# Self attention stage: other places in a step for the gated copies and for one value mixing

## What was changed

Both bundles of ScalarE ("mask" of row tiles 0 and 2) and the gated copy of row tile 1 on VectorE go to the end of the third quarter, behind the queries. Before, tile 0 stood in the second quarter behind the turn back, tile 1 in the third, tile 2 at the end of the fourth. The five value mixings for the next step, before three in the first quarter and two in the fourth, are now two in the first, one at the end of the third and two in the fourth. The amount of work of every engine is the same.

```diff
@@ def self_plan
             for d in range(parts):
                 put(front, s, d, *maxima[2 * d:2 * d + 2])
-            for d, mixes in ((0, (0, 1, 2)), (3, (3, 4))):
-                put(late if d else before, s, d, *[("vmix", s + 1, e) for e in mixes])
+            for d, mixes in ((0, (0, 1)), (2, (2,)), (3, (3, 4))):
+                put(before if d == 0 else late, s, d, *[("vmix", s + 1, e) for e in mixes])
         if s + 2 < steps:
             put(tail, s, 0, ("K", s + 2))
             put(tail, s, 2, ("q", s + 2))
         if s:
             front[s * parts].insert(0, ("recip", s - 1))
-            put(tail, s, 1, ("back", s - 1), ("mask", s - 1, 0))
-            put(tail, s, 2, ("mask", s - 1, 1))
-            put(late, s, 3, ("mask", s - 1, 2))
+            put(tail, s, 1, ("back", s - 1))
+            put(late, s, 2, ("mask", s - 1, 1), ("mask", s - 1, 0), ("mask", s - 1, 2))
         if s > 1:
             put(late, s, 0, ("mask", s - 2, 3))
```

## The computation

```python
def _L1_ffn_ref(x, Wq, Wk, Ws, Wd, Wv, Wo):
    ...
    q = (x @ Wq).reshape(b, t, h, dh).transpose(0, 2, 1, 3)
    k = (x @ Wk).reshape(b, t, h, dh).transpose(0, 2, 1, 3)
    gl_v = (x @ Ws).reshape(b, t, h, e)
    wv = _topk_mask(gl_v, SEL) * jax.nn.sigmoid(gl_v)
    xv = jnp.einsum('btd,edk->btek', x, Wv)
    v = jnp.einsum('bthe,btek->bhtk', wv, xv)
    scores = jnp.einsum('bhid,bhjd->bhij', q * scale, k)
    probs = jax.nn.softmax(scores, axis=-1)
    attn = jnp.einsum('bhij,bhjd->bihd', probs, v)
    gl_o = (x @ Wd).reshape(b, t, h, e)
    mask_o = _topk_mask(gl_o, SEL)
    out = jnp.einsum('bthe,bthk,ekd->btd', mask_o, attn, Wo)
    return out
...
x = x + _L1_ffn_ref(_layernorm(x, axis=-1), ...)
```

## Where the time went without the edit

| | before |
|---|---|
| time, median of 3 runs | 2502.98 us (2502.49 to 2504.49) |
| time of the profiled execution | 2505.09 us |
| span of the profiled execution | 2503.3 us |
| TensorE (PE) busy | 2331.0 us, 93% |
| VectorE (DVE) busy | 1675.0 us, 67% |
| ScalarE (ACT) busy | 1189.4 us, 48% |
| GpSimd (POOL) busy | 922.8 us, 37% |
| from 2170 to 2300 us of the span: PE, DVE, ACT busy | 114.19, 103.57, 61.69 us of 130 |
| granted TensorE clock in the same stretch, share of full speed | 0.85 |

### Profiler output for the unedited kernel

The page is one execution under the profiler, slowest core; times in us unless marked ns, Lnnn a source line. Parts: engine busy times, 40 slices in busy tenths (PEclk is TensorE's granted clock), DMA queues, the critical chain, the costliest instruction groups (busy, mean ns, idle before and its releaser), DMA issues. The chain is left out here.

```text
span 2503.3 us, 35267 instructions
## 1 busy us (share of the span) xinstructions
PE 2331.0 (93%) x13184; PEld 1499.1 (60%) x13184; DVE 1675.0 (67%) x2846; ACT 1189.4 (48%) x1896; POOL 922.8 (37%) x535
## 2 busy tenths in 40 slices
PE   4999999999999889799999999999999868889897
PEld 3555665655665578565566556655655456556665
DVE  4998798799888666545544554455455447878794
ACT  4666456456555320245543554455345413444454
POOL 3522222222122010176765775666567611001010
PEclk9999999999999989799999999999999977888887
DMA  4000000100010031300000000000000010000000
GB/s 114 20 1 26 18 1 1 43 1 1 1 60 1 2 88 43 86 13 1 1 26 18 1 1 26 18 1 1 1 26 1 1 54 9 1 1 26 18 1 26
DMA packets 62650, 48.65 MB, mean 19 GB/s; under 512 B 12242, under 2 KB 61970, under 8 KB 62482
## 3 DMA queue, kind: packets, MB, share of 16 engines
q1 hardware_dynamic: 62484, 46.40, 6.1%
HBM read 38.01 MB, written 8.39 MB: 19 GB/s over the span
## 5 line engine op out<-in xcount | busy, mean ns | idle before, releaser
L437 POOL TENSOR_TENSOR cross_acc_pool<-cross_acc_pool,cross_probs 128x1024 f32<-128x1024 f32 x186 | 443.6, 2385 | 44.5 <-ACT cross_probs L541 24.1
L660 DVE TENSOR_REDUCE cross_part<-cross_ring 128x1 f32<-128x512 f32 x512 | 324.1, 684 | 140.1 <-PE cross_ring L812 140.0
L423 POOL TENSOR_TENSOR latent_KR<-latent_rot 128x256 f32<-128x256 f32 x128 | 172.7, 1349 | 562.2 <-DVE latent_rot L654 562.2
L541 ACT ACTIVATE cross_probs<-cross_scores 128x1024 f32<-128x1024 f32 x256 | 250.0, 1025 | 101.9 <-PE cross_scores L845 99.6
L541 ACT ACTIVATE latent_probs<-latent_scores 128x1024 f32<-128x1024 f32 x256 | 247.2, 1017 | 74.9 <-PE latent_scores L841 74.9
L688 DVE TENSOR_TENSOR latent_acc_dve<-latent_acc_dve,latent_probs 128x1024 f32<-128x1024 f32 x192 | 258.9, 1349 | 10.4 <-DVE latent_acc_dve L688 0.5
L861 PE MATMUL latent_outT<-latent_probs,latent_VN 128*64 128x512 f32 x1024 | 247.9, 605 | 4.0 <-DVE latent_probs L675 3.9
L861 PE MATMUL cross_outT<-cross_probs,cross_VN 128*64 128x512 f32 x1024 | 248.0, 605 | 0.0
L675 DVE TENSOR_SCALAR latent_probs<-latent_probs 128x2048 f32<-128x2048 f32 x128 | 157.9, 1234 | 25.3 <-ACT latent_probs L541 25.3
L1152 POOL TENSOR_TENSOR self_acc_pool<-self_probs 128x1024 f32<-128x1024 f32 x16 | 39.3, 2456 | 350.0 <-ACT self_probs L1214 350.0
L733 PE MATMUL latent_ring<-latent_WH,latent_CTH 128*128 128x256 f32 x512 | 156.2, 305 | 1.1 <-DVE latent_newt L709 1.1
(11 more groups left out here) (303 smaller groups left out, 5606.3 us busy)
## 6 DMA issues: line engine op xcount, KB each, us to landing
C<-in_ctx_dram SPq DMA_DIRECT2D x8, 1024.0 KB, 6.9
XN<-x_after SPq DMA_DIRECT2D x12, 512.0 KB, 4.5
x_after<-X SPq DMA_DIRECT2D x10, 512.0 KB, 2.9
X<-x_after SPq DMA_DIRECT2D x10, 512.0 KB, 4.0
XN<-in_x_dram SPq DMA_DIRECT2D x4, 512.0 KB, 3.9
WRAW<-in_L_xattn_Wq_dram SPq DMA_DIRECT2D x16, 128.0 KB, 2.6
WRAW<-in_L_xattn_Wkv_dram SPq DMA_DIRECT2D x16, 128.0 KB, 2.6
X<-in_x_dram SPq DMA_DIRECT2D x4, 512.0 KB, 3.8
```

The lines of the kernel that those rows point to most:

```text
L423: nc.gpsimd.tensor_tensor(KR[:, 2 * t:2 * t + 2, :], rot1s[n % 2][:, :, :], rot2s[n % 2][:, :, :], ALU.add)\
L437: nc.gpsimd.tensor_tensor(acc_pool[:, :, :], first[:, :, :], probs[g % PROBS][:, :, :], ALU.add)\
L541: nc.scalar.activation(probs[g % PROBS][:, :, :], scores[g % 2][:, :, :], ACT.Exp, scale=SCALE)\
L660: nc.vector.reduce_max(part[:, qt, h, i:i + 1], bank[:, :], AX.X).then_inc(taken, 1)
```

## Forecast, written ahead of the run

TensorE sets the pace in the self attention, with stops for late ScalarE or VectorE work. 2503 - 14 (waits) + 10 (mixing) = 2499 us, less 2 us for the clock: 2497 us, range 2486 to 2508 us.

## Timing with the edit

About level: a run takes 0.31% less time than it did.

The changed kernel takes 2496.81 us (median of 11 runs, 2489.72 to 2499.95) beside 2503.51 us of the kernel before in the same series (11 runs): ratio 0.9969, 95% interval 0.996 to 0.9978, so 6.7 us or 0.27% faster. The profiled execution took 2491.03 us, one of the quicker ones; the one of before took 2505.09 us. So the traces differ by 14 us, the medians by 6.7.

The account below looks back on a forecast made before the run.

Parts of the forecast that it names:

- The bundle ahead of the turned copies: Self attention: ScalarE's 2.49 us of gated copies for row tile 0 delays TensorE; moving it takes 14 us off the path.
- the bundle leaving the end of the step: ScalarE, end of each step: this bundle was hidden behind the scores, so moving it gives nothing.
- the term of the clock: TensorE behind its stops: shorter stops let it run longer at its higher granted clock, estimated at 2 us.
- The six waits: TensorE behind ScalarE's bundle: three for turned rows, 2.5 us off each; three for the turned mixture, 2.3 us off each.
- The mixing that moved: VectorE: 1.4 us leaves the first quarter, only lengthening idle time, and lands in the third, putting back 10 us.
- seven waits for the reciprocal: TensorE waits 7 times for VectorE's reciprocal; the mixing landing ahead of it costs seven times 1.4 us, 10 us.
- other steps absorb it: In the steps without those seven waits, VectorE waits for the totals and absorbs the moved mixing.
- The other side: Mixing shows in nearly all 16 steps, 22 us, copies give only 7 us: 2518 us at worst; slower by over 0.2%, chance 0.23.

## Looking back

### Why the prediction was right, and where its sizes were off

**The main cause.** The kernel is 6.7 us faster because two effects nearly cancel. Moving the gated copies alone gave 2484.24 us beside 2503.9 us, a gain of 20 us: a bundle of 2.49 us no longer stands on ScalarE ahead of the copies that TensorE waits for. Moving the value mixing alone gave 2513.85 us, a loss of 10 us, since VectorE then reaches the reciprocal, the maxima and the shifts of the third and fourth quarter later; on top of the moved copies it costs 12.6 us (2496.81 less 2484.24 us). The prediction had these two effects in the right places, as 16 us of gain and 10 us of loss. That its sum, 2497 us, came within 0.2 us of the measured time is luck: the gain was under-sized by 4 us and the loss by 3.

**The bundle ahead of the turned copies: right.** The prediction said that TensorE's waits behind ScalarE's bundle for row tile 0 are the gain, and that the bundle leaving the end of the step gives nothing. With the bundle of tile 0 moved (and the VectorE copy of tile 1) the kernel took 2484.99 us; with that of tile 2 in its place, 2505.05 us. Copies moved only in the second and third pair of each sequence, where turned rows or a turned mixture pass through ScalarE, gave 2484.01 us; moved only in the other two pairs, 2504.1 us.

**Its size: too small, since the term of the clock was.** The forecast took off 14 us of waiting and 2 us for the clock, and 20 us came. In the 15 steps between the first and the last copy of the shifts, the kernel with the copies alone had 10.3 us less idle time of TensorE and 7.2 us less busy time, at a granted clock of 0.85 beside 0.83 of full speed. The six waits themselves fell as forecast (for the turned rows 9.7 to 2.2 us; for the turned mixture 7.2 us to none), but 5.1 us came back as waits for the queries' low half (10.1 to 15.2 us) and 2.5 us as waits of the turns for a maximum (1.2 to 3.7 us), while those for the reciprocal fell by 2.8 us (11.8 to 9.0 us). So idle time was over-sized by some 4 us and the clock under-sized by 5 us. The clock belongs to the gain. At one stop of 3.24 us behind a bundle it fell from 2.4 to 1.2 GHz and stayed there for about 10 us; in the changed kernel, where this stop is 0.71 us, the low stretch began behind two later stops and lasted 3.4 us.

**The mixing that moved: right in direction and size, the path wider than said.** The prediction said that the first quarter had nothing to gain, since VectorE waits there for the keys' high half. That idle time went from 22.5 to 42.2 us: what the mixing left there was spent waiting. It priced the third quarter at seven waits for the reciprocal, 10 us, and 10 us were measured alone, 12.6 us with the copies moved. But the waits for the reciprocal carry only part: with the copies moved, they rose from 9.0 to 16.0 us of 9.5 us more idle time; the rest lies mostly at maxima (0.5 to 3.2 us) and shifts (1.0 to 2.5 us). Moved alone, the mixing also cost 6.0 us of busy time, the clock falling from 0.83 to 0.81, which the forecast had not priced; on top of the copies the traces show no such cost (353.3 and 353.0 us busy), and the 9.2 us by which their 15 steps differ are less than the 12.6 us between the medians.

**That other steps absorb it: borne out in part.** With the mixing moved in the steps of the second pair alone, on top of the copies, the kernel took 2485.77 us beside 2484.24 us, inside the spread, and in the traces the 15 steps were not longer (395.3 us beside 395.7). In the traces the steps of the second pair took 117.5 us before and 116.9 us with the mixing alone (from copy of shifts to copy of shifts), those of the first and third pair 221.3 and 236.7 us; but with the copies moved and the mixing in every step the second pair's rose too, from 109.7 to 112.5 us. That the moved copies had used the slack there is a guess, against which the kernel with the mixing in this pair alone speaks: there the pair's steps took 107.2 us.

**The other side.** The prediction's way to a slower kernel, the mixing showing in nearly all steps, did not occur with one mixing. It does with two: with a second one in the third quarter the kernel took 2524.76 us, 28 us more than with one. TensorE then waited 13.1 us, beside 2.5 us, for the negated maxima. Their slack was going already: the product that reads them started right behind them (0.1 us) at 1 of 16 places with no mixing in the third quarter, at 3 with one and at 9 with two. TensorE's busy time rose as well, by 11.7 us in the 15 steps.

**What it left on the table.** The copies without the mixing are the better change. Giving VectorE's copy of tile 1 to ScalarE as a third bundle, except in the last step of all, gave 2478.81 us, 27.1 us under the kernel before in its series. With the third bundle in the last step too it was 2484.03 us, and TensorE waited 12.1 us for the last mixing instead of 9.7 us; the intervals of these two and of the copies alone overlap, so the order of the three isn't settled.

### What to carry to other kernels

Price a moved item at both ends separately: in the place that it leaves, by what the engine will do with the freed time (here VectorE only waited 20 us longer for ScalarE), and in the place where it lands, by all who read that engine next, since slack is spent only once: here one more item cost 12.6 us and the next one 28 us. Run the halves of a combined reordering alone; here one gave 20 us and the other took 10 to 13 of them, which the sum of 6.7 us doesn't show. And look at where an item runs beside GpSimd before moving it there.

### What the runs showed of the hardware

A VectorE addition with both inputs in SBUF, 0.69 us by itself, took 2.77 us when GpSimd's 2.56 us addition had started 0.33 us before it. It ended 0.54 us behind GpSimd's (2227.82 beside 2227.28 us in the trace). With the last mixing put behind the reciprocal and the first two maxima, this happened in each of the 15 steps (3 times to the multiplication ahead of the addition), and VectorE's busy time there was 20 us longer for the same work; when GpSimd's sum was made to start behind the third mixing and a gated copy was put later, the time fell from 2494.52 to 2482.59 us and the mean of the additions from 1082 to 692 ns. VectorE's maxima, which read PSUM, never took over 0.69 us in any of these traces. The Trainium skill, "SBUF — State Buffer", section "SBUF: two separate sides", calls the port pair that the two engines share an exclusive lock, taken for a whole instruction by whichever starts first; a VectorE operation with two SBUF inputs is among those that take part, against a GpSimd operation that reads SBUF. The trace agrees with this rule: the addition stood still until GpSimd was about done and then ran for 0.54 us more, near its own 0.69 us within the profile's looseness for GpSimd's ends.

The granted clock fell within a long stop of TensorE and came back only well behind it. In the kernel before it went from 2.4 to 1.2 GHz inside a stop of 3.24 us and was back about 10 us after its fall; products for the turned rows that start 0.23 us apart in the changed kernel started 0.43 us apart there. The same products of 15 steps took 366.5 us of busy time at a mean of 0.81 of full speed, 360.6 us at 0.83, 353.3 us at 0.85 and 344.7 us at 0.87. It is no accident of single traces: over all executions the mean clock of the whole span was 0.954 with the copies alone, 0.949 to 0.950 in the kernel before and 0.947 with the mixing alone.

How much of an edit's effect comes by the clock varied from all to nothing. It was 7.2 of 17.5 us with the copies moved, 6.0 of 13.3 us with the mixing moved, none of 9.2 us with the mixing on top of the copies, and all of 7.8 us with the third bundle on ScalarE. Nor did the clock follow the sum of the idle time: with two mixings moved TensorE stood still for 71.4 us and had 0.82, with one and the copies left in place 60.0 us and 0.81. Where the stops lie must matter too, which no run here takes apart.
